# The last batch's expert sum: three pairs folded from 16-bit parts, the fourth pair's term folded by itself

### Which function is being tuned?

```python
w_dense = jnp.sum(jax.nn.one_hot(top_i, E, dtype=xf.dtype) * top_w[..., None], axis=1)
out = jnp.zeros_like(xf)
for e in range(E):
    h = jax.nn.gelu(xf @ W1[e] + b1[e], approximate=False)
    out = out + w_dense[:, e:e + 1] * (h @ W2[e] + b2[e])
...
h = h + _L0_ffn_ref(_layernorm(h, axis=-1), ...)
```

### What does the change do?

In the last batch the third pair's term is no longer added by GpSimd but by VectorE, in one instruction of 1024 columns, right behind the products. VectorE then makes the two 16-bit parts of this sum of three pairs, in a buffer where the gate weights of an earlier pair lay. TensorE folds these parts and the biases of all eight tiles, and leaves the eight accumulations in PSUM open. The fourth pair's term is not added to the sum: each half is folded in 32 bits into the open accumulations, as soon as its product is there. The first half's product waits for that half's matmuls alone. The reduction of the class token over its experts moves from ahead of the third pair's products to behind the last ones.

```diff
--- before.py
+++ after.py
@@ -71,6 +71,8 @@
         Phi, Plo = (later(2 * SEQ * k, 2 * SEQ).bitcast(F16).rearrange("p (r n) -> p r n", r=4) for k in range(2))
         hid_first = later(0, 4 * SEQ).rearrange("p (r n) -> p r n", r=4)
         wspread = later(4 * SEQ, 2 * SEQ).rearrange("p (r n) -> p r n", r=2)
+
+        last_split = wspread[:, 0, :].bitcast(F16).rearrange("p (g n) -> p g n", g=2)
         own = 6 * SEQ
         diff = later(own + AD, AE).rearrange("p (t e f) -> p t e f", e=E, f=E)
         equal = later(own + AD + AE, AE).rearrange("p (t e f) -> p t e f", e=E, f=E)
@@ -291,6 +293,10 @@
         sum_ready = sem("sum_ready")
         sum_hi = sem("sum_hi")
         sum_lo = sem("sum_lo")
+        last_first = sem("last_first")
+        last_added = sem("last_added")
+        last_hi = sem("last_hi")
+        last_lo = sem("last_lo")
         fold_done = sem("fold_done")
         tokens_done = sem("tokens_done")
         hcls_done = sem("hcls_done")
@@ -1168,6 +1174,8 @@
                 nc.vector.tensor_tensor(ocls[:, :, :], ps[0:B, 7, :].rearrange("p (e d) -> p e d", d=D),
                                         weights[0:B, B * TILES, :].unsqueeze(2).broadcast_to([B, E, D]), ALU.mult).then_inc(ocls_step, 1)
                 nc.vector.tensor_tensor(mine, ps[0:B, 6, 0:D], mine, ALU.add).then_inc(ocls_step, 1)
+
+            def class_token_sum():
                 dve.wait_ge(ocls_step, 2)
                 nc.vector.tensor_reduce(scls[:, :], ocls[:, :, :].rearrange("p e d -> p d e"), AX_X, ALU.add).then_inc(ocls_step, 1)
                 dve.wait_ge(ocls_step, 3)
@@ -1243,15 +1251,28 @@
                         split_sum(b - 1)
 
 
+            def split_last():
+
+                p = PAIRS - 2
+                dve.wait_ge(sum_ready, (B - 1) * (PAIRS - 1) + p - 1)
+                dve.wait_ge(term_ready, 2 * ((B - 1) * PAIRS + p + 1))
+                nc.vector.tensor_tensor(esum, esum, eterm, ALU.add).then_inc(last_added, 1)
+                dve.wait_ge(last_added, 1)
+                nc.vector.tensor_copy(last_split[:, 0, :], esum).then_inc(last_hi, 1)
+                dve.wait_ge(last_hi, 1)
+                nc.vector.tensor_tensor(last_split[:, 1, :], esum, last_split[:, 0, :], ALU.subtract).then_inc(last_lo, 1)
+
+            split_last()
             p = PAIRS - 1
             dve.wait_ge(spread_copied, B * PAIRS)
-            dve.wait_ge(pair_done, B * PAIRS)
-            dve.wait_ge(sum_ready, B * p - 1)
             for k in range(2):
                 part = slice(512 * k, 512 * k + 512)
+                if k == 0:
+                    dve.wait_ge(last_first, 1)
+                else:
+                    dve.wait_ge(pair_done, B * PAIRS)
                 nc.vector.tensor_tensor(eterm[:, part], ps[:, 4 + k, :], wspread[:, p % 2, part], ALU.mult).then_inc(term_ready, 1)
-                dve.wait_ge(term_ready, 2 * B * PAIRS - 1 + k)
-                nc.vector.tensor_tensor(esum[:, part], esum[:, part], eterm[:, part], ALU.add).then_inc(sum_ready, 1)
+            class_token_sum()
             for k in range(2):
                 tokens = h_tok[:, (B - 1) * TILES + 4 * k:(B - 1) * TILES + 4 * k + 4, :]
                 dve.wait_ge(fold_done, B + k)
@@ -1377,7 +1398,7 @@
                 gate_power(b + 1)
                 if b == 1:
                     rstd(N2 + 3, 128, TILES + 1)
-                for p in range(1, PAIRS - 1):
+                for p in range(1, PAIRS - 1 if b < B - 1 else PAIRS - 2):
                     add_term(b, p)
 
 
@@ -1831,6 +1852,8 @@
                         x = 2 * u + o
                         last = nc.tensor.matmul(ps[64 * o:64 * o + 64, 4 + k, :], w2_sb[:, tile_at(x), :], hid(x)[:, 512 * k:512 * k + 512],
                                                 start=(u % 2 == 0), stop=(u % 2 == 1))
+                    if b == B - 1 and u == HT // 2 - 1 and k == 0:
+                        last.then_inc(last_first, 1)
                 if u % 2 == 1:
                     last.then_inc(pair_done, 1)
                 else:
@@ -1843,17 +1866,18 @@
                     last = nc.tensor.matmul(ps[:, 6 + k, :], sel_sb[rows, p, :], weights_of(b)[rows, :], start=True, stop=True)
                 last.then_inc(spread_done, 1)
 
-            def fold_sum(b, tiles=range(TILES), bank=6):
-
-                for i in tiles:
-                    to = ps[:, bank, D * i:D * i + D]
-                    if b < B - 1:
-                        for g in range(2):
-                            nc.tensor.matmul(to, esplit[:, g, 128 * i:128 * i + 128], fold16[:, :], start=(g == 0), stop=False)
-                    else:
-                        nc.tensor.matmul(to, esum[:, 128 * i:128 * i + 128], fold[:, :], start=True, stop=False)
-                    nc.tensor.matmul(to, weights_of_tile(b, i), B2A[:, i // 4, :], start=False, stop=False)
-                    last = nc.tensor.matmul(to, weights_of_tile(b, i), B2B[:, i // 4, :], start=False, stop=True)
+            def fold_parts(b, i, to, parts16, start, stop):
+
+                for g in range(2):
+                    nc.tensor.matmul(to, parts16[:, g, 128 * i:128 * i + 128], fold16[:, :], start=(start and g == 0), stop=False, skip_group_check=not stop)
+                for g, W in enumerate((B2A, B2B)):
+                    last = nc.tensor.matmul(to, weights_of_tile(b, i), W[:, i // 4, :], start=False, stop=(stop and g == 1), skip_group_check=not stop)
+                return last
+
+            def fold_sum(b):
+
+                for i in range(TILES):
+                    last = fold_parts(b, i, ps[:, 6, D * i:D * i + D], esplit, True, True)
                 last.then_inc(fold_done, 1)
 
             def beside_first(u):
@@ -1964,9 +1988,14 @@
                 experts(b)
             outputs(B - 1, HT // 2 - 1)
             pe.wait_ge(spread_copied, B * PAIRS)
+            pe.wait_ge(last_lo, 1)
+            for i in range(TILES):
+                fold_parts(B - 1, i, ps[:, 6 + i // 4, D * i:D * i + D], last_split, i % 4 == 0, False)
             for k in range(2):
-                pe.wait_ge(sum_ready, B * (PAIRS - 1) + k)
-                fold_sum(B - 1, range(4 * k, 4 * k + 4), 6 + k)
+                pe.wait_ge(term_ready, 2 * B * PAIRS - 1 + k)
+                for i in range(4 * k, 4 * k + 4):
+                    last = nc.tensor.matmul(ps[:, 6 + k, D * i:D * i + D], eterm[:, 128 * i:128 * i + 128], fold[:, :], start=False, stop=(i % 4 == 3), skip_group_check=True)
+                last.then_inc(fold_done, 1)
 
 
 # ---- launch: one core; inputs and outputs as the reference has them ----
```

### What does the profiler show before the change?

One profiled execution on the slowest core, in us unless ns is written; L12 is line 12 of the kernel. 1 busy time (PEld: TensorE's weight loads), 2 busy tenths in 40 slices (PEclk: granted clock), 3 DMA queues, 4 the chain that ended last, 5 costly groups with the idle time before them and its releaser, 6 DMA issues.

```text
span 290.8 us, 6121 instructions
## 1 busy us (share of the span) xinstructions
PE 265.0 (91%) x2509; PEld 125.2 (43%) x2509; DVE 190.0 (65%) x363; ACT 189.0 (65%) x224; POOL 120.8 (42%) x87
## 2 busy tenths in 40 slices
PE   0899999998999798897989999899999999999974
PEld 0754434345655465564766333233223322242424
DVE  3264577958887787778969677868762566292153
ACT  0113634659869778769987686876678567767710
POOL 1012520595895773985921323530732023340330
PEclk9999999999999799999999999999999999999996
DMA  7999991101000100000000000001000000001001
GB/s 163 276 329 341 273 197 31 38 2 37 2 2 2 37 2 2 0 2 3 2 2 2 1 2 0 0 2 37 0 2 0 20 19 2 0 1 38 0 2 36
DMA packets 18311, 13.90 MB, mean 48 GB/s; under 512 B 7884, under 2 KB 17486, under 8 KB 18284
## 3 DMA queue, kind: packets, MB, share of 16 engines
q1 hardware_dynamic: 13636, 9.06, 13.4%
q10 hardware_dynamic: 4648, 4.46, 5.5%
HBM read 11.68 MB, written 1.05 MB: 44 GB/s over the span
## 4 chain that ended last, share of the span: by engine, by line
PE 57%; DVE 17%; ACT 12%; DMA 5%; issue 5%; SPq 2%; POOL 2%; DVEq 0%; ACTq 0%; POOLq 0%
PE ps L1832 14%; PE ps L1812 7%; PE ps L1598 6%; DMA xs<-x_dram 5%; PE ps L1399 4%; PE ps L1617 4%; PE ps L1814 4%; ACT xs L644 3%; PE ps L1569 3%; ACT xs L659 3%; DVE xs L1190 2%; DVE mpart L968 2%; PE ps L1624 1%; DVE chosen L1045 1%; PE ps L1429 1%
## 5 line engine op out<-in xcount | busy, mean ns | idle before, releaser
L1339 POOL TENSOR_TENSOR xs<-xs 128x1024 f16<-128x1024 f32 x24 | 51.3, 2152 | 21.3 <-ACT xs L659 19.9
L1369 POOL TENSOR_TENSOR xs<-xs 128x1024 f32<-128x1024 f32 x11 | 26.1, 2368 | 49.5 <-DVE xs L1190 49.5
L718 ACT ACTIVATE xs<-ps,b_sb 128x1024 f32<-128x1024 f32 x32 | 33.9, 1111 | 15.3 <-PE ps L1815 15.3
L644 ACT ACTIVATE xs<-ps 128x1024 f16<-128x1024 f32 x32 | 33.2, 1037 | 6.9 <-PE ps L1598 6.6
L1190 DVE TENSOR_TENSOR xs<-ps,xs 128x512 f32<-128x512 f32 x30 | 19.3, 683 | 28.1 <-PE ps L1832 20.4
L968 DVE TENSOR_REDUCE mpart<-ps 128x1 f32<-128x512 f32 x48 | 31.5, 688 | 8.0 <-PE ps L1569 7.9
L1812 PE MATMUL ps<-FA,WA 128*128 128x512 f16 x128 | 33.3, 381 | 1.7 <-ACT xs L659 1.3
L659 ACT ACTIVATE xs<-ps 128x1024 f32<-128x1024 f32 x32 | 33.2, 1038 | 1.9 <-POOL xs L1339 1.9
L1399 PE MATMUL ps<-xs,G 128*64 128x512 f32 (+1 forms) x160 | 33.0, 544 | 1.1 <-DVE G L783 0.9
L1832 PE MATMUL ps<-xs,w_sb 128*64 128x512 f32 x128 | 30.8, 602 | 0.7 <-DVE xs L1190 0.7
L718 ACT ACTIVATE QA<-ps,b_sb 128x1024 f32<-128x1024 f32 x16 | 16.9, 1110 | 11.3 <-PE ps L1815 11.3
(11 more groups left out here) (237 smaller groups left out, 534.9 us busy)
## 6 DMA issues: line engine op xcount, KB each, us to landing
xs<-x_dram ACTq DMA_DIRECT2D x3, 1024.0 KB, 16.4
xs<-x_dram SPq DMA_DIRECT2D x3, 1024.0 KB, 19.2
w1f<-w_dram SPq DMA_DIRECT2D x2, 512.0 KB, 16.1
out_dram<-h_tok SPq DMA_DIRECT2D x3, 256.0 KB
wf_sb<-wf_dram SPq DMA_DIRECT2D x1, 630.0 KB
xs<-x_dram SPq DMA_DIRECT2D x1, 576.0 KB, 9.4
xs<-x_dram ACTq DMA_DIRECT2D x1, 576.0 KB, 10.8
KA<-ktab_dram SPq DMA_DIRECT2D x4, 128.0 KB, 12.0
```

The source lines that it names most:

```text
L644: nc.scalar.activation(Phi[:, t % PART_RING, :], banks(2 * (t % 2), 2), ACT.Exp).then_inc(phi_done, 1)
L718: nc.scalar.activation(hid(x), banks(2 * (x % 2), 2), ACT.Gelu, bias=b1_sb[:, n:n + 1], scale=1.0 / WSCALE).then_inc(gelu_done, 1)
L1339: nc.gpsimd.tensor_tensor(Plo[:, t % PART_RING, :], P32[:, t % P_RING, :], Phi[:, t % PART_RING, :], ALU.subtract).then_inc(plo_done, 1)
```

### What were the times without the change?

| | us |
|---|---|
| median of 3 runs | 290.68 |
| profiled execution: its time | 292.63 |
| profiled execution: its span | 290.8 |
| TensorE busy with matmuls (PE) | 265.0 (91%) |
| VectorE busy (DVE) | 190.0 (65%) |
| matmuls of the third pair's second half end | 278.1 |
| VectorE: third pair's products | 278.31 to 279.58 |
| VectorE: last pair's product and sum, first half, begin | 282.88 |
| TensorE idle before the folds | 1.66 |
| TensorE: folds of the last batch | 284.44 to 287.96 |
| granted TensorE clock 285 to 286, 286 to 288 | 1.00, 0.51 |

### Faster or slower?

The kernel now needs 0.68% less time.

| | before | after |
|---|---|---|
| median, us (13 runs each, one series) | 291.16 | 289.35 |
| lowest to highest | 290.27 to 293.21 | 288.73 to 291.06 |
| profiled execution: its time | 292.63 | 290.62 |
| profiled execution: its span | 290.8 | 288.8 |
| the last sixteen expert matmuls begin | 279.13 | 279.12 |

The ratio after to before is 0.9932, 95% interval 0.9906 to 0.9959: 0.7% faster, some 2.0 us. Both profiled executions reach the last sixteen expert matmuls at the same time, so their spans can be set side by side: 2.0 us of difference, all of it behind these matmuls.

What follows compares the result with a forecast made beforehand. Bound by a chain, not a busy engine: last expert matmuls, VectorE's product and sum, folds, last token add, store. Last add 1.9 us earlier, 0.2 us charged for stores; written as 290.68 - 1.8 = 288.9 us, range 287.8 to 290.5.

Steps and rivals of the forecast that it cites:

- VectorE's add, cast and subtraction end near 282.85, in idle time: VectorE's gap behind the third pair's products: add 1.35 us, cast 0.69, subtraction 1.23, from about 279.5 to near 282.85.
- 16-bit parts fold at 0.11 us a tile, 32-bit ones at 0.25 to 0.28: TensorE's last folds: eight tiles of 16-bit parts 0.9 us, to about 283.9; then eight 32-bit folds, ending near 286.0.
- The clock stays up since the idle time vanishes: TensorE during the 32-bit folds: vanished idle time makes it likely the clock stays up, so they end near 286.0.
- Holding back the class token's reduction is worth about 0.1 us: VectorE, last batch: the third pair's products start only some 0.1 us earlier, since their matmuls end at 278.1.
- The two stores, closer together, cost 0.2 us: End of the kernel: the stores follow each other by half a microsecond rather than two; 0.2 us charged.
- The other side: the clock falls near 283 us, and the time ends near 291.3: Last folds: being short matmuls they lower the clock; parts take 1.9 us, 32-bit folds 4, time near 291.3 us.

### Why was the prediction right?

The forecast was 288.9 us from 290.68 us, 1.8 us less; 289.35 us was measured, 1.8 us under the 291.16 us of the kernel before in the same series. The path was foreseen rightly. That the two differences agree to a tenth is in part luck, as the end of this section shows.

The main cause is that most of the fold was taken off the end of the chain, which took two things together: the order and the cheap 16-bit parts. In the kernel before, nothing of the last batch's fold could begin before VectorE had finished the sum's first half with all four pairs in it, 1.6 us behind the last expert matmul. In the changed kernel the three pairs' part runs while VectorE multiplies the fourth pair, in 1.09 us, and only eight 32-bit folds remain behind it, 1.83 us. How much this is worth at an undisturbed clock is shown by the kernel before with TensorE's idle time filled with extra matmuls: from the start of the last sixteen expert matmuls to the end of the last token add it took 8.42 us, the changed kernel 7.29, so 1.13 us. The order by itself is worth nothing of this: with the three pairs' sum folded first but in 32 bits, thus with sixteen 32-bit folds in place of eight, the same distance was 8.50 us. What the 16-bit parts are worth without the order was not tried. The kernel before as it is took 9.27 us in its profile; of the other 0.85 us, 0.76 are folds at half clock and 0.09 a slower start behind the idle time.

Point by point:

- *VectorE's add, cast and subtraction end near 282.85, in idle time.* Right: 282.90. The add was mis-sized, 1.24 us for an estimated 1.35, but it began 0.2 us later. These three steps fill VectorE's idle time to the last tenth: the folds began 0.26 us behind the expert matmuls. That they are on the path was shown by giving the add back to GpSimd, which needs 2.4 us for it: the folds began and the kernel ended 1.1 us later by the profile.
- *16-bit parts fold at 0.11 us a tile, 32-bit ones at 0.25 to 0.28.* Right, nearly: eight tiles of parts with their biases took 0.93 us from their first start to the start of the next folds, 0.12 each (1.09 us to their last end), and the eight 32-bit folds 1.83 us from there, 0.23 each. With the cast and subtraction taken out and the sum folded in 32 bits the end came 1.21 us later, so the parts are worth their 1.9 us on VectorE. The weight loads point to the reason: sixteen of 128 columns took 1.87 us in 32 bits, 0.12 each, while the 16-bit ones, each with a matmul of 64 columns beside it, follow each other at 0.03 us. The Trainium skill, "TensorE: Matmul & The Clock Gate", section "Weight-path perf modes — Fast Weight Load (FWL) and DoubleRow", says that loads of 128 weights are made faster for any type but 32-bit floats; the trace agrees in the direction. Its four times is the pace of load and matmul together; no run separates the load, for which the page has about two times measured.
- *The clock stays up since the idle time vanishes.* Right in the outcome of the profile, at 1.00 through all folds where the kernel before fell to 0.51; as a rule it was too simple. Holding the changed kernel's folds back made TensorE idle 1.46 us, and the clock fell to 0.50 in the profile; the folds took 3.74 us instead of 2.92. Yet nine of that kernel's twelve executions had a mean granted clock of 0.997 or more, where the profiled one had 0.986. With the add on GpSimd TensorE idled 1.36 us and the clock held. So idle time gives the clock an occasion to fall, which some executions take and others do not, and the change takes the occasion away: a mean granted clock of 0.992 or less, lower than one fall in the middle of the program makes it (0.993 to 0.994 in two profiles), is found in 19 of 35 executions of the kernel before, in two of twelve with the changed kernel's folds held back, and in none of the thirteen of the changed kernel nor of the twelve of the kernel before with its idle time filled. The Trainium skill, "TensorE: Matmul & The Clock Gate", section "Part 1: The HAM clock gate (the "warmup" mystery)", has the clock follow how busy the array has been recently, and calls the number of slow matmuls at a kernel's start variable from run to run. The profiles before and after agree with the first, 0.51 after 1.66 us of idle time and 1.00 after 0.26; the executions just counted vary too, here at the kernel's end.
- *Holding back the class token's reduction is worth about 0.1 us.* By the traces at most that: the third pair's products began at 278.31 before and at 278.29 after, there 0.1 us behind the end of their matmuls, which came 0.1 us later. The reduction now stands ahead of the first token add on VectorE, but the second one, which sets the end, still waits 0.38 us for TensorE, so it is off the path. It was not tried by itself.
- *The two stores, closer together, cost 0.2 us.* Wrong: from the last token add to the end of the span both kernels took 2.4 us, and the four variants 2.4 to 2.5. The last add ended 1.99 us earlier, and the span was 2.0 us shorter. The sum has a slip here too: 1.9 us less and 0.2 us charged make 1.7, not the 1.8 that was subtracted.
- *The other side: the clock falls near 283 us, and the time ends near 291.3.* It did not come. By its own terms, 1.9 and 4 us of folds from 283.0, the last add would end near 289.4, 1.0 us later than before, which makes some 291.7 and not 291.3.

Where luck came in: the forecast took its 1.9 us from one profiled execution of the kernel before, whose folds ran partly at half clock, and subtracted them from a median over executions, of which by the count above 19 of 35 show so low a clock. Filling the idle time gave a ratio of 0.9983 (0.9952 to 1.0014), which neither shows nor excludes the 0.85 us as an average; 19 of 35 times 0.76 us would be 0.4 us, an estimate that takes each such fall to cost what the profile's did.

Among executions with a mean granted clock of 0.997 or more, thus with little or no fall of the clock anywhere, the spans were 288.6 to 289.3 us for the kernel before (four, middle 288.9) and 286.9 to 287.8 us for the changed one (nine, middle 287.5), in two series: 1.4 us, nearer the 1.13 us than the whole 2.0. The kernel before with its idle time filled has 288.5 there (six), and the changed one with the sum folded in 32 bits 288.8 (nine): 1.0 us for order and 16-bit parts together, and again nothing for the order alone.

The medians' 1.8 us holds something else besides. Of the kernel before, 15 of 35 executions had a span 1.3 us or more above its middle of 288.9; of the changed one, three of 13 were as far above its 287.5. A fall of the clock in the middle of the program, ahead of anything that was changed, cost 1.7 us by the profiles and would put an execution there. Whether the change makes such falls rarer, or chance did, no run shows.

### What carries over to other kernels?

Where a sum ends in a linear step, that step can be applied to the finished part of the sum while the last term is still being computed, and added up in PSUM; what is then left behind the last term is one term's share. It pays only where the early part is cheap enough to be done meanwhile: here it was with 16-bit parts (1.09 us), and was not in 32 bits (2.58 us, and the whole 1.13 us gone). Count the preparing work against the idle time of the engine that does it: here add, cast and subtraction on VectorE just fitted, and the same add on the slower engine cost 1.1 us. And where TensorE waits shortly before its last small matmuls, look at the granted clock of these: in one profile the half clock cost 0.76 us, two thirds of what the moved work gained, though not every execution pays it.

### What did the runs show of the hardware?

- TensorE's granted clock fell from 1.00 to 0.50 during the folds after 1.46 and 1.66 us of idle time and held after 1.36, 0.26 and 0.17 us; one profile each, and nine of twelve executions of the kernel with 1.46 us had a mean granted clock of 0.997 or more, thus no such fall, so no limit can be read from them.
- Matmuls of 64 columns, each with a fresh load of 128 x 128 weights, follow each other at 0.03 us in 16 bits; in 32 bits each tile's matmul shows as two records of load and matmul and takes 0.23 us.
- The add of two 128 x 1024 32-bit tiles took 1.23 us on VectorE, less than twice the 0.69 of 512 columns, and 2.35 us on GpSimd.
- The time from the last token add to the end of the span was 2.4 to 2.5 us in all six profiles, though the two last stores became ready between 0.8 and 2.1 us apart.
